# Four attentions and three feed-forward stages on one core: folding without a barrier, output folding dealt in front of the first tiles

## The chip, the core and the metric

The program runs as one kernel on one core of a Trainium2 chip. Its time is the device time of one execution in microseconds (us). The core has TensorE (PE, matmuls), VectorE (DVE), ScalarE (ACT), GpSimd (POOL) and SyncE (SP, which issues the DMAs). Each engine works through its own list of instructions in order; where one engine needs another's result it waits on a semaphore.

## What is computed

The input x is 2 x 1024 rows of 256. It goes through four pairs of attention and feed-forward, each with a residual and a layer normalisation in front. The keys and values of every attention are a context of 77 rows per batch:

```python
x = x + L0_xattn(layernorm(x), ctx, ctx, fside, mask, ...)   # 16 heads of 64, scores times fside
x = x + L0_ffn(layernorm(x), ...)                            # 16 experts and a shared one
x = x + L1_xattn(layernorm(x), ctx, ctx, ...)                # 16 heads of 64, no bias, no mask
x = x + L1_ffn(layernorm(x), ...)
x = x + L2_xattn(layernorm(x), ..., ctx, ...)                # additive: tanh(text + feature) . w
x = x + L2_ffn(layernorm(x), ...)                            # 8 experts, weights by zone
x = x + L3_xattn(layernorm(x), ctx, ctx, mask, ...)          # 16 heads of 16
x = x + L3_ffn(layernorm(x), ...)                            # weights and activations quantised
```

In short names the stages are a0, f0, a1, f1, a2, f2, a3, f3. f1, a2 and f2 run interleaved and are called the middle here.

## The kernel before

**Folding.** With only 77 keys, an attention never makes queries or values of its own. For each of a0, a1 and a3 the kernel first folds the weights (`attention`, from L319). TensorE makes the K and V products of the context (`pe_kv`, L419), each head group of 128 rows in a bank of its own, and VectorE writes them, with bias and scale, into block-diagonal matrices BDK and BDV (`dve_kv`, L436); GpSimd clears BDV before that (`pool_zeros`, L432). The scale stands in the tile `group`, which VectorE scales first (L437). Where there is a bias, VectorE then works it into WqT (L459 to L462). After that come fourteen fold jobs (`pe_fold`, L472): four A jobs, A = Wq BDK, and ten VO jobs, VO = BDV Wo, two row blocks each. ScalarE copies each result out of PSUM (`act_fold`, L505), and VectorE makes the low part of A, and in a1 and a3 of VO, that three-pass matmuls need (`dve_fold`, L528). Job i waits for the copy and the low part of job i-2, since two sets of three banks are used in turn. In a3 `dve_fold` also takes the four extremes of f3's weights (`extremes`, L266) and makes its scales (L548 to L556). Then the first tile's statistics (L577) and a barrier over all engines (L587).

**Tiles.** 16 tiles of 128 queries follow as a pipeline: each engine's body is called with a step t and works on tile t minus a lag. TensorE (`pe_main`, L649) turns the normalised input of tile t, makes the scores of tile t-1 in three groups, and turns the probabilities and multiplies them by VO for tile t-3. ScalarE (`act_main`, L925) normalises (a1, a3), copies, and takes exponentials (in a0 of tile t-1, in a1 and a3 of tile t-2). VectorE (`dve_main`, L752) takes maxima or, in a0, multiplies by the factors fside and adds the mask (tile t-3), makes the low part of the input (tile t-2), sums exponentials (tile t-4) and adds the output to x (tile t-6). GpSimd (`pool_main`, L1039) subtracts maxima and divides by sums. The first LEAD steps are written out, the others are a loop of two steps. SyncE loads the weights of the next stage and, in a0, the factors and masks, two tiles of factors at a time (`sp_side_late`, L634; `load_weights_after`, L219). In a3 the tile steps also prepare f3: ScalarE scales its weights (`scale_weights`, L983), VectorE rounds them (`round_weights`, L872).

**The middle.** Its work is cut into four chunks of 512 rows. A planner written by hand (L1715 to L1790) gives each piece of work a due time with `put(at, name, chunk, index)`; the list is sorted by time, and every engine takes its pieces in that order. In a chunk a2 has 40 groups of tanh (ScalarE) and rho (TensorE), 20 pairs of them; then rho is turned (`turn_rho`), VectorE does softmax, gate and update (`soft`, `dots`, `apply`), and f2's input is normalised and turned (`put_normalise(3, ...)`). f2's sixteen pieces `up3` and `down3` of a chunk are spread over the next chunk's 40 steps, from `F3(c)` on:

```python
put_normalise(3, c, A + 5.4, 0.5)
...
    at = F3(c) + 2.5 * m
    put(at, "up3", c, m)
    ...
    put(at + 5.1, "down3", c, m)
```

Of the kernel before, what the change touches and what calls it, by code (L numbers as in the profile page):

```python
# [15 lines left out]
F32 = mybir.dt.float32  # L16
# [4 lines left out]
ALU = mybir.AluOpType  # L21
# [69 lines left out]
def build(nc, d, only=range(8)):  # L91
    ctx = ExitStack()
    with ctx:
# [225 lines left out]
        def attention(L):  # L319
# [29 lines left out]
            F = Region(shared, weights_at[n][0])  # L349
# [59 lines left out]
            if early:  # L409
                parts["sync"].append(lambda eng: load_weights_after(n, eng))  # L410
                assert F.at <= weights_at["f3_"][0]

# [5 lines left out]

            def pe_kv(eng):  # L419
                for i in range(2 * nm):  # L420
# [3 lines left out]
                    if i >= 4:  # L424
                        eng.wait_ge(kv_taken, kv0 + i - 3)
                    for kt in range(KT):
                        ins = eng.matmul(bank(i % 4, 0, B * S2), w[:, kt, P * m:P * m + P], ctxT[:, kt, :],
                                         start=kt == 0, stop=kt == KT - 1)
# [6 lines left out]

            def dve_kv(eng):  # L436
                eng.tensor_scalar(group[:, 1, :], group[:, 0, :], L.scale, None, ALU.mult).then_inc(prep, 1)  # L437
# [3 lines left out]
                for i in range(2 * nm):  # L441
                    m, v = i % nm, i // nm
                    if i == nm:
                        eng.wait_ge(v_weights_loaded, v_until[n])
                        eng.wait_ge(zeros_made, done0 + 1)
                    eng.wait_ge(kv_ready, kv0 + i + 1)
                    for b in range(B):
                        src = bank(i % 4, b * S2, S2).unsqueeze(1).broadcast_to([P, g, S2])
# [5 lines left out]
                if L.biased:  # L454


                    eng.wait_ge(weights_loaded, loads_until[n])
                    for m in range(nm):
                        ins = eng.tensor_scalar(wqT[:, m, 1:D], wqT[:, m, 1:D], wqT[:, m, 0:1], None, ALU.subtract)  # L459
                    ins.then_inc(prep, 1)  # L460
                    eng.wait_ge(prep, prep0 + 2)
                    eng.tensor_copy(wqT[:, :, 0], bq[:]).then_inc(prep, 1)  # L462
# [3 lines left out]
            jobs = [("A", b, kt) for b in range(B) for kt in range(KT)]  # L466
            jobs += [("VO", b, r) for b in range(B) for r in range(0, NR, 2)]

            def is_split(kind):
                return kind == "A" or L.split_out  # L470

            def pe_fold(eng):  # L472
                eng.wait_ge(kv_taken, kv0 + 2 * nm)
# [4 lines left out]
                for i, (kind, b, k) in enumerate(jobs):  # L478
                    if i >= 2:

                        eng.wait_ge(fold_taken, fold0 + i - 1)
                        if is_split(jobs[i - 2][0]):
                            eng.wait_ge(fold_lo_taken, lo0 + sum(is_split(j[0]) for j in jobs[:i - 1]))
                    b0 = 3 * (i % 2)
                    if kind != "VO":
                        for off, h0, h1 in BANKS:
                            for m in range(nm):
                                lo, hi = max(h0 * S2, m * seg), min(h1 * S2, (m + 1) * seg)
                                if lo < hi:
                                    o = b0 * BANK + off + lo - h0 * S2  # L490
                                    ins = eng.matmul(psum[:, o:o + hi - lo], wqT[:, m, P * k:P * k + P], BDK[:, b, m, lo - m * seg:hi - m * seg],
                                                     start=True, stop=True)
                    else:
                        for r in (k, k + 1):
                            rows = P if r < NR - 1 else RLAST
                            ms = [m for m in range(nm) if m * seg < P * r + rows and (m + 1) * seg > P * r]
                            for m in ms:
                                c = P + P * r - m * seg
# [2119 lines left out]
```

## Time and profile before

| | us |
|---|---|
| median of 3 runs | 1650.44 (1647.56 to 1653.11) |
| the profiled execution | 1647.74 |
| its span | 1645.8 |
| TensorE busy | 1429.8 (87%) |
| VectorE busy | 1066.8 (65%) |
| ScalarE busy | 850.2 (52%) |
| GpSimd busy | 374.4 (23%) |

By the profile a0 runs from 0 to 233 us (its folding until 52), f0 to 491, a1 to 683 (folding until 540), the middle to 1368, a3 to 1565 (folding until 1414), f3 to 1646. In the rows, L281 to L283 are the three passes of a split matmul, L491 the A jobs, L499 the VO jobs, L693 the turning of probabilities, L1826 the turning of normalised input in the middle, L1869 rho, L1877 the turning of rho, L1918 down3. A line of the timeline merges neighbours of one kind: start, duration from first to last, engine, line, operation, output and input, shape, count; in brackets how long the engine was idle before it and what ended that. PEclk is the granted clock of TensorE as a share of full speed.

### The profile page before, as it was taken

The numbers are of one execution on the slowest core, as the hardware profiler recorded it, in microseconds if no ns is written. First come the engines' busy times: TensorE is split into PE (matmuls) and PEld (weight loads), VectorE is DVE, ScalarE is ACT, GpSimd is POOL, SyncE is SP. The second block draws the span as 40 slices with busy tenths as digits, with TensorE's granted clock in tenths as the row PEclk, the third lists the DMA queues.
The fourth block names the chain that finished last, engine by engine and source line by source line (L and its number), as shares of the span: only waits on it lengthen the run. The fifth ranks groups of instructions, "written<-read, shape, count | busy, mean of one in ns | idle before, by whom it ended". The sixth has DMA issues, their size and how long they took to land.

```text
span 1645.8 us, 23602 instructions
## 1 busy us (share of the span) xinstructions
PE 1429.8 (87%) x7864; PEld 1089.2 (66%) x7864; DVE 1066.8 (65%) x2403; ACT 850.2 (52%) x1583; POOL 374.4 (23%) x310
## 2 busy tenths in 40 slices
PE   6799968999987799877889999899899796699975
PEld 5677856888876698765335556565556684588942
DVE  4688866765676577622665766565655556699966
ACT  1466643222212555422987896786785112455575
POOL 1344343222221365411010000000000000266610
PEclk9899989999999899988999999999999899799998
DMA  8433120000000200040000000000000001000001
GB/s 251 156 78 77 31 103 1 1 1 0 0 0 1 76 1 0 9 177 0 1 1 1 1 1 1 1 1 1 1 1 0 1 1 56 0 1 1 0 1 52
DMA packets 33402, 44.60 MB, mean 27 GB/s; under 512 B 11779, under 2 KB 29317, under 8 KB 30758
## 3 DMA queue, kind: packets, MB, share of 16 engines
q1 hardware_dynamic: 33318, 43.51, 8.0%
q8 instruction: 49, 0.80, 0.2%
q14 instruction: 35, 0.29, 0.1%
HBM read 41.41 MB, written 2.10 MB: 26 GB/s over the span
## 4 chain that ended last, share of the span: by engine, by line
PE 42%; issue 27%; DVE 17%; ACT 8%; POOL 5%; DVEq 1%; POOLq 0%; DMA 0%; ACTq 0%; SPq 0%
PE psum L281 8%; PE psum L282 7%; PE psum L283 7%; PE psum L1869 4%; PE psum L1918 4%; POOL f_h_lo L1429 3%; PE psum L1848 3%; PE psum L693 2%; DVE a_sm L779 2%; ACT a_ring L1959 2%; DVE a_sc L823 1%; ACT a_ring L1966 1%; PE psum L711 1%; ACT a_pr L1030 1%; PE psum L1858 1%
## 5 line engine op out<-in xcount | busy, mean ns | idle before, releaser
L1966 ACT ACTIVATE a_ring<-a_fT,a_txt 128x512 f32<-128x512 f32 x306 | 194.2, 712 | 2.8 <-PE psum L1869 2.8
L2149 DVE TENSOR_SCALAR a_ring<-a_fT,a_txt 128x512 f32<-128x512 f32 x310 | 128.8, 482 | 86.0 <-PE psum L1869 85.5
L1959 ACT ACTIVATE a_ring<-a_ring 128x2048 f32<-128x2048 f32 (+1 forms) x80 | 146.8, 1855 | 32.9 <-DVE a_ring L2149 32.6
L1869 PE MATMUL psum<-a_ring,a_wide 128*32 128x512 f32 x1232 | 153.5, 602 | 8.5 <-ACT a_ring L1959 6.5
L1053 POOL TENSOR_TENSOR a_pr<-a_pr,a_rs 128x1232 f32<-128x1232 f32 x48 | 108.0, 2250 | 201.7 <-DVE a_rs L783 201.7
L2015 POOL TENSOR_TENSOR rstd<-ve,mhalf 128x4 f32<-128x4 f32 x12 | 13.0, 1085 | 553.7 <-DVE ve L2104 553.7
L281 PE MATMUL psum<-a_A,a_lnT 128*128 (+2 forms) x288 | 115.9, 402 | 20.8 <-DVE a_lnT_lo L834 20.1
L1918 PE MATMUL psum<-f_wd,m_h 128*128 128x256 f32 x512 | 121.1, 379 | 0.3 <-DVE x L2229 0.2
L936 ACT ACTIVATE a_pT<-psum 128x512 fp32r<-128x512 f32 (+1 forms) x144 | 65.4, 487 | 95.1 <-PE psum L693 94.6
L281 PE MATMUL psum<-a_VO,a_pT 128*128 (+1 forms) x320 | 95.1, 297 | 14.6 <-DVE a_pT_lo L768 12.9
L1918 PEld LDWEIGHTS psum<-f_wd,m_h 128*128 128x128 f32 x512 | 96.8, 189 | 16.4 <-issue 0.6
L283 PE MATMUL psum<-a_A,a_lnT_lo 128*128 (+2 forms) x288 | 104.8, 364 | 0.0
L282 PE MATMUL psum<-a_A_lo,a_lnT 128*128 (+2 forms) x288 | 104.7, 363 | 0.0
L1429 POOL TENSOR_TENSOR f_h_lo<-f_h,f_h_hi 128x512 fp32r<-128x512 f32 x48 | 63.8, 1328 | 169.2 <-ACT f_h_hi L1397 169.2
L1408 ACT ACTIVATE f_th<-psum 128x512 f32<-128x512 f32 x48 | 28.7, 598 | 133.3 <-PE psum L283 133.3
L281 PE MATMUL psum<-m_lnT,f_wg_hi 128*128 128x512 f32 x192 | 91.2, 475 | 6.7 <-DVE m_lnT_lo L2118 4.2
L1869 PEld LDWEIGHTS psum<-a_ring,a_wide 128*32 128x32 f32 x1232 | 33.7, 109 | 92.8 <-issue 62.1
L282 PE MATMUL psum<-a_VO_lo,a_pT 128*128 (+1 forms) x320 | 90.0, 281 | 0.0
L283 PE MATMUL psum<-a_VO,a_pT_lo 128*128 (+1 forms) x320 | 89.9, 281 | 0.0
L779 DVE TENSOR_REDUCE a_sm<-a_pr 128x16 f32<-128x1232 f32 (+1 forms) x48 | 61.2, 1274 | 29.8 <-ACT a_pr L1030 14.9
L2229 DVE SCALAR_TENSOR_TENSOR x<-psum,f_cw,x 128x256 f32<-128x256 f32 x128 | 54.1, 478 | 40.1 <-PE psum L1918 40.1
L693 PE MATMUL psum<-ident,a_pr 128*128 128x128 f32 x480 | 71.2, 281 | 9.7 <-POOL a_pr L1053 9.7
(327 smaller groups left out, 3736.8 us busy)
## 6 DMA issues: line engine op xcount, KB each, us to landing
a_fs<-in_fside SPq DMA_DIRECT2D x8, 1232.0 KB, 7.1
a_mk<-in_mask SPq DMA_DIRECT2D x4, 616.0 KB, 9.1
a_wk<-in_a_Wk SPq DMA_DIRECT2D x2, 1024.0 KB, 4.9
a_wv<-in_a_Wv SPq DMA_DIRECT2D x2, 1024.0 KB, 7.3
a_wqT<-in_a_WqT SPq DMA_DIRECT2D x2, 1024.0 KB, 9.3
a_wo<-in_a_Wo SPq DMA_DIRECT2D x2, 1024.0 KB, 11.2
x<-in_x SPq DMA_DIRECT2D x2, 1024.0 KB, 13.7
f_wg<-in_f_wg SPq DMA_DIRECT2D x1, 2048.0 KB, 8.5
```

Source lines behind the costliest of these rows:

```text
L281: eng.matmul(out, w_hi, v_hi, start=start, stop=False, skip_group_check=True)
L282: eng.matmul(out, w_hi, v_lo, start=False, stop=False, skip_group_check=True)
L283: return eng.matmul(out, w_lo, v_hi, start=False, stop=stop, skip_group_check=True)
L693: ins = eng.transpose(psum[0:rows, o:o + P], pr[i][:, P * r:P * r + rows], ident[:])
L779: eng.tensor_reduce(sm[:, i, h0:H], pr[i][:, h0 * S2:HK].rearrange("p (h k) -> p h k", k=S2), AX, ALU.add).then_inc(s["sum_steps"], 1)
L1053: eng.tensor_tensor(v, v, rs[:, i, :].unsqueeze(2).broadcast_to([P, H, S2]), ALU.mult).then_inc(s["probs_done"], 1)
L1429: eng.tensor_tensor(h_lo[m % 4][:], h[m % 2][:], h_hi[m % 4][:].bitcast(F32), ALU.subtract).then_inc(lo_done, 1)
L1869: ins = eng.matmul(bank(RHO)[32 * q:32 * q + 32], wide[:, e, 31 - r:63 - r], ring[i % RING][:, q, :], start=k == 0, stop=r == last and e = ...
L1918: ins = eng.matmul(bank(O0 + q // 2, D * (q % 2), D), h[j % 4][:, P * q:P * q + P], d3[:, k, :], start=k % 2 == 0 and q % 2 == 0, stop=k % ...
L1959: eng.activation(to[:, 0:len(ts), :], to[:, 0:len(ts), :], ACT.Tanh).then_inc(tanh_done, 1)
L1966: ins = eng.activation(to[:, q, :], fT[c % 2][:, e, :], ACT.Tanh, bias=txt[:, e, col:col + 1])
L2149: ins = eng.tensor_scalar(ring[i % RING][:, q, :], fT[c % 2][:, e, :], txt[:, e, col:col + 1], None, ALU.add)
```

## The change

1. **Memory.** BDK and BDV lie at the upper end of the free memory, so that the tile buffers do not overlap them. The loads of the next stage's weights in a0 and a1 wait until TensorE has done all fold jobs, and GpSimd's tile work in a0 waits for all K and V products.
2. **K and V products.** The V products use banks 6 and 7 alone, two deep. The scaling of `group` is ScalarE's. In a3 the bias goes into WqT ahead of the V half; in a0 it stays behind it.
3. **A jobs.** They wait for the K half and the biased WqT only. The statistics and the normalisation of tile 0 stand inside the A part of `dve_fold` and `act_fold`. In a3 three of the four extremes stand there too, two of them ahead of the low parts; the fourth is in VectorE's tile step 3 and the scales in step 4.
4. **VO jobs.** No barrier between folding and tiles. Batches (0, 1), (2, 3, 4), (5, 6, 7), (8, 9) are dealt out at the start of the tile steps 0 to 3 of TensorE and ScalarE, ahead of the scores, with one bank for each job (6 and 5 in turn); their low parts lie in VectorE's steps 2 to 5. Job v waits for the copy (and low part) of job v-2; from job 1 on all low parts of A must be done. The first product of tile 0 waits for all of VO.
5. **a3.** LEAD is 12 instead of 8; weight scaling moves from the steps 0 to 4 to the steps 4 to 8, rounding from 6 and 7 to 8 and 10.
6. **The planner of the middle.** F3(c) is 1.6 later, the normalisation of f2's input, the logits and the last two down3 of a chunk get other times. At the second and third chunk's end TensorE's order goes from `up3 13, down3 11, turn_rho, up3 14, down3 12, rho 0-3, up3 15, down3 13, rho 4-5, turn, turn, logits, up3 0, down3 14` to `turn_rho, up3 13, down3 11, rho 0-3, up3 14, down3 12, rho 4-5, up3 15, down3 13, turn, down3 14, rho 6-7, turn, down3 15, logits, up3 0`.

The core of the diff:

```diff
-            F = Region(shared, weights_at[n][0])
+            blocks_end = min(weights_at[o][0] for o in (n, "f3_"))
+            F = Region(blocks_end - B * nm * (2 * seg + 2 * P) * 4, blocks_end)
...
+            def kv_bank(i):
+                return i % 4 if i < nm else 6 + i % 2
...
+            def act_group(eng):
+                eng.wait_ge(k_weights_loaded, k_until[n])
+                eng.activation(group[:, 1, :], group[:, 0, :], ACT.Copy, scale=L.scale).then_inc(prep, 1)
...
             def dve_kv(eng):
-                eng.tensor_scalar(group[:, 1, :], group[:, 0, :], L.scale, None, ALU.mult).then_inc(prep, 1)
                 if not L.biased:
                     eng.memset(kvb[:], 0.0).then_inc(prep, 1)
...
                     if i == nm:
+                        if L.biased and not L.fside:
+                            bias_in_weights(eng)
...
             def pe_fold(eng):
-                eng.wait_ge(kv_taken, kv0 + 2 * nm)
+                eng.wait_ge(kv_taken, kv0 + nm)
...
+            def pe_fold_out(eng, batch):
+                if batch[0] == 0:
+                    eng.wait_ge(kv_taken, kv0 + 2 * nm)
+                for v in batch:
+                    kind, b, k = jobs[NA + v]
+                    if v >= 1:
+                        eng.wait_ge(fold_taken, fold0 + NA + max(v - 1, 0))
+                        eng.wait_ge(fold_lo_taken, lo0 + NA + (max(v - 1, 0) if L.split_out else 0))
...
             def dve_fold(eng):
+                if not L.fside:
+                    take_statistics(eng, 0, 0)
+                if early:
+                    extremes(eng, 0)
+                    extremes(eng, 1)
+                for i, (kind, b, k) in enumerate(jobs[:NA]):
...
+                    if early and i == 1:
+                        extremes(eng, 2)
+                    if L.fside and i == 0:
+                        eng.wait_ge(x_loaded, 16 * B)
+                        take_statistics(eng, 0, 0)
+                    if L.fside and i == 2:
+                        normalise_tile(eng, 0, 0)
...
-            barrier()
...
                 def sp_side_late(eng):
+                    eng.wait_ge(fold_ready, ready0 + len(jobs))
                     load_weights_after(n, eng)
...
+                            if not has_before(T, 1):
+                                eng.wait_ge(fold_lo_taken, lo0 + NA)
...
+                        if k == 0 and not has_before(T, 1):
+                            eng.wait_ge(fold_taken, all_taken)
+                            eng.wait_ge(fold_lo_taken, all_lo)
...
+                    if isinstance(t, int) and t < len(BATCHES):
+                        pe_fold_out(eng, BATCHES[t])
                     scores(0)
...
+                    if isinstance(t, int) and 2 <= t < 2 + len(BATCHES):
+                        dve_fold_out(eng, BATCHES[t - 2])
+                        if early and t == 3:
+                            extremes(eng, 3)
+                        if early and t == 4:
+                            weight_scales(eng)
...
+                    if isinstance(t, int) and t < len(BATCHES):
+                        act_fold_out(eng, BATCHES[t])
                     take_scores(0)
...
             def F3(c):
-                return 40 * (c + 1) + 8
+                return 40 * (c + 1) + 9.6
...
-                put_normalise(3, c, A + 5.4, 0.5)
-                put(A + 7.4, "logits", c)
-                put(A + 7.6, "tanh_logits", c)
+                put_normalise(3, c, A + 5.0, 1.1)
+                put(A + 9.2, "logits", c)
+                put(A + 9.4, "tanh_logits", c)
...
-                    put(at + 5.1, "down3", c, m)
+                    put(at + {NG3 - 2: 3.2, NG3 - 1: 1.6}.get(m, 5.1), "down3", c, m)
```

## Rows read from the trace of the kernel before

**Rows 1.** The chain that ended last, whole span: shares by engine.
```profile
PE 42%; issue 27%; DVE 17%; ACT 8%; POOL 5%; DVEq 1%; POOLq 0%; DMA 0%; ACTq 0%; SPq 0%
```

**Rows 2.** Busy time by stretch (its columns first): a1's folding.
```profile
core 0: us, PE busy (x) PEld busy (x) DVE busy (x) ACT busy (x) POOL busy (x), PEclk, DMA share, GB/s
...
491.00:540.00 49.00, 35.63 (x197) 30.88 (x196) 30.80 (x71) 12.48 (x33) 5.93 (x3) 0.97 0.00 1
```

**Rows 3.** Timeline of VectorE, a0: last low part of A, multiplications of tiles 1, 2.
```profile
start us, us, engine line op out<-in xcount [idle before <-releaser]
...
35.97 1.57 DVE L536 TENSOR_TENSOR a_A_lo<-psum,a_A 128x462 fp32r<-128x462 f32 x3 [0.53 <-ACT a_A L513]
...
65.83 0.58 DVE L805 TENSOR_TENSOR a_sc<-psum,a_fs 128x462 f32<-128x462 f32 x1
...
75.68 0.58 DVE L805 TENSOR_TENSOR a_sc<-psum,a_fs 128x462 f32<-128x462 f32 x1
```

**Rows 4.** Timeline of TensorE, a0: output folding, first scores.
```profile
37.69 13.62 PE L499 MATMUL psum<-a_wo,a_BDV 128*128 128x256 f32 x62 [0.56 <-DVE a_A_lo L536]
...
54.77 0.48 PE L281 MATMUL psum<-a_A,a_lnT 128*128 128x462 f32 x1 [0.99 <-DVE a_lnT_lo L834]
```

**Rows 5.** Timeline of ScalarE, a0: table load, last exponentials of tile 0.
```profile
25.78 1.28 ACT L513 ACT_TABLE_LOAD   x1 [25.78 <-PE psum L491]
...
61.79 2.85 ACT L965 ACTIVATE a_pr<-a_sc,a_mx 128x77 f32<-128x77 f32 x10
```

**Rows 6.** Timeline of SyncE's queue, a0: factors of tile 4 and later.
```profile
73.37 41.26 SPq L389 DMA_DIRECT2D a_fs<-in_fside  x3
```

**Rows 7.** DMA issues of 40 to 130 us: KB each, median us to landing.
```profile
a_fs<-in_fside SPq DMA_DIRECT2D x3, 1232.0 KB, 7.5
...
f_wu<-in_f_wu SPq DMA_DIRECT2D x1, 1536.0 KB, 12.8
```

**Rows 8.** Timeline of GpSimd, a1's folding: the clearing.
```profile
492.54 5.57 POOL L433 MEMSET a_BDV<- 128x6560 f32 x1 [3.18 <-DVEq L154]
```

**Rows 9.** Timeline of VectorE, a1: group scaling, last low part, tile 0's maximum.
```profile
492.65 5.48 DVE L437 TENSOR_SCALAR a_group<-a_group 128x2 f32<-128x2 f32 x1 [0.22 <-DVEq L154]
...
519.69 1.57 DVE L536 TENSOR_TENSOR a_A_lo<-psum,a_A 128x462 fp32r<-128x462 f32 x3 [0.53 <-ACT a_A L513]
...
549.33 1.44 DVE L795 TENSOR_REDUCE a_mx<-a_sc 128x16 f32<-128x1232 f32 x1 [0.23 <-ACT a_sc L949]
```

**Rows 10.** Timeline of TensorE, a1: A fold, scores of tiles 0, 1, turning.
```profile
508.32 4.47 PE L491 MATMUL psum<-a_BDK,a_wqT 128*128 128x154 f32 x32 [1.18 <-DVE a_BDV L450]
...
543.28 0.75 PE L281 MATMUL psum<-a_A,a_lnT 128*128 128x462 f32 x1 [0.93 <-DVE a_lnT_lo L834]
...
549.15 0.48 PE L281 MATMUL psum<-a_A,a_lnT 128*128 128x462 f32 x1 [0.32 <-DVE a_lnT_lo L834]
...
558.50 1.97 PE L693 MATMUL psum<-ident,a_pr 128*128 128x128 f32 x8 [3.66 <-POOL a_pr L1053]
```

**Rows 11.** Timeline of TensorE, a3: A fold, first scores.
```profile
1379.26 6.38 PE L491 MATMUL psum<-a_BDK,a_wqT 128*128 128x462 f32 x16 [7.91 <-DMA f_b<-in_f_b]
...
1418.24 0.75 PE L281 MATMUL psum<-a_A,a_lnT 128*128 128x462 f32 x1 [0.93 <-DVE a_lnT_lo L834]
```

**Rows 12.** Timeline of VectorE, a3: the first of the extremes.
```profile
1396.76 2.27 DVE L270 TENSOR_REDUCE s<-f_w 128x8 f32<-128x2048 f32 x1
```

**Rows 13.** Timeline of TensorE, middle: turning of rho, of f2's input.
```profile
1015.62 0.60 PE L1877 MATMUL psum<-ident,a_rhoT 128*128 128x128 f32 x4
...
1031.90 0.66 PE L1826 MATMUL psum<-ident,m_lnx 128*128 128x128 f32 x4 [1.03 <-DVE m_lnx L2112]
```

**Rows 14.** Busy time by stretch: two ends of chunks in the middle.
```profile
1030.00:1042.00 12.00, 6.58 (x29) 4.31 (x20) 7.02 (x16) 6.37 (x10) 0.43 (x1) 0.72 0.00 1
...
1276.00:1292.00 16.00, 7.10 (x23) 5.06 (x22) 8.73 (x25) 2.36 (x4) 1.01 (x1) 0.68 0.00 0
```

**Rows 15.** TensorE's waits, 905 to 1368: us in total, times, longest us.
```profile
PE psum L1826 <- DVE m_lnx L2112: 9.5, 5, 5.1
...
PE psum L1869 <- ACT a_ring L1959: 0.7, 1, 0.7
```

**Rows 16.** TensorE's waits, 683 to 905: us in total, times, longest us.
```profile
PE psum L1869 <- ACT a_ring L1959: 5.8, 7, 1.3
```

More of the change, by code:

```diff
@@ L477, in pe_fold @@
                     eng.wait_ge(bo_loaded, 16)
-                for i, (kind, b, k) in enumerate(jobs):
+                for i, (kind, b, k) in enumerate(jobs[:NA]):
                     if i >= 2:
                         eng.wait_ge(fold_taken, fold0 + i - 1)
-                        if is_split(jobs[i - 2][0]):
-                            eng.wait_ge(fold_lo_taken, lo0 + sum(is_split(j[0]) for j in jobs[:i - 1]))
+                        eng.wait_ge(fold_lo_taken, lo0 + i - 1)
                     b0 = 3 * (i % 2)
[L485 to L498, printed above, removed]
-                                ins = eng.matmul(psum[0:rows, (b0 + r - k) * BANK:(b0 + r - k) * BANK + D],
-                                                 BDV[:, b, m, c:c + rows], wo[:, m, :],
-                                                 start=m == ms[0], stop=m == ms[-1])
@@ new lines, in pe_fold @@
+                    for off, h0, h1 in BANKS:
+                        for m in range(nm):
+                            lo, hi = max(h0 * S2, m * seg), min(h1 * S2, (m + 1) * seg)
+                            if lo < hi:
+                                o = b0 * BANK + off + lo - h0 * S2
+                                ins = eng.matmul(psum[:, o:o + hi - lo], wqT[:, m, P * k:P * k + P], BDK[:, b, m, lo - m * seg:hi - m * seg],
+                                                 start=True, stop=True)
@@ L502, in pe_fold @@
                     ins.then_inc(fold_ready, 1)
             parts["tensor"].append(pe_fold)
+            VO_BANKS = (6, 5)
+            all_taken = fold0 + len(jobs) + (1 if L.split_out else 0)
+            all_lo = lo0 + NA + (len(jobs) - NA + 1 if L.split_out else 0)
+            def pe_fold_out(eng, batch):
[6 more added lines that the diff above has]
+                        eng.wait_ge(fold_lo_taken, lo0 + NA + (max(v - 1, 0) if L.split_out else 0))
+                    for r in (k, k + 1):
+                        rows = P if r < NR - 1 else RLAST
+                        ms = [m for m in range(nm) if m * seg < P * r + rows and (m + 1) * seg > P * r]
+                        for m in ms:
+                            c = P + P * r - m * seg
+                            ins = eng.matmul(bank(VO_BANKS[v % 2], D * (r - k), D)[0:rows], BDV[:, b, m, c:c + rows], wo[:, m, :],
+                                             start=m == ms[0], stop=m == ms[-1])
+                    ins.then_inc(fold_ready, 1)
@@ new lines, in attention, with act_fold_out @@
+            parts["scalar"].append(act_fold)
+            def act_fold_out(eng, batch):
+                for v in batch:
+                    kind, b, k = jobs[NA + v]
+                    o = VO_BANKS[v % 2]
+                    eng.wait_ge(fold_ready, ready0 + NA + v + 1)
+                    if k + 1 < NR - 1:
+                        ins = eng.activation(VO[:, b, k:k + 2, :].rearrange("p a n -> p (a n)"), bank(o), ACT.Copy)
+                    else:
+                        eng.activation(VO[:, b, k, :], bank(o, 0, D), ACT.Copy)
+                        to = last_VO[0:RLAST, b, :] if L.split_out else VO[0:RLAST, b, k + 1, :]
+                        ins = eng.activation(to, bank(o, D, D)[0:RLAST], ACT.Copy)
@@ L602, in attention @@
                 pT = [M2(n + f"pT{i}", [P, NR, P]) for i in range(2)]
[L603 to L608 removed]
+            LEAD = 12 if early else 6
             if early:
```

174 lines of the change are left out of this document (89 added, 85 removed).

## The prediction

> **What bounds the kernel now.** I read the chain of waits first, then the stages, then each stage's timelines. On the chain [rows 1] TensorE has 42%, but 27% is "issue", time in which an engine waits for nothing that the profile shows, and VectorE has 17%: no single engine is the bound, each stage has its own. The stages [rows 2] show where TensorE is poorly used: it works 35.63 of the 49 us in which a1 folds its weights. So a change to the foldings is worth what it takes off the serial way to the first tile's scores, less what it gives back inside the tile loop; a change to the middle's order is worth only the holes that it fills.
>
> **a0.** Now: K and V products, A jobs, their low parts until 37.54 [rows 3], then ten VO jobs, 62 of whose matmuls take 13.62 us until 51.3 (0.22 each, about 1.5 us a job), barrier, statistics, and the first scores at 54.77, 3.5 us later [rows 4]. The change keeps the A jobs where they are: they wait for the biased WqT, which in a0 stays behind the V half. It takes three things off the way.
> - ScalarE's first use moves from the first A copy to the scaling of the group tile. The table load of 1.28 us, now between the first fold matmuls and their copy [rows 5], falls beside the K products: A ends 1.28 earlier, at 36.26.
> - The first tile's scores stand at step 1, so they need only batches 0 and 1, five jobs. Job 0 runs beside the last A low parts, jobs 1 to 4 after them: 4 x 1.5 = 6.0.
> - Barrier, statistics and normalisation, the 3.5 us, lie beside the A fold.
>
> First scores at 36.26 + 6.0 = 42.3, that is 12.5 earlier. Given back: jobs 5 to 9 (7.5 us) stand ahead of the scores of tiles 1 and 2, and the copy that frees job 7's bank is queued on ScalarE behind tile 0's exponentials, whose last group of ten takes 2.85 us [rows 5]. VectorE sets a0's tile loop (from 65.83 to 75.68, 9.85 us a tile [rows 3]), so only part of that shows; the nearest row is that of 2.85 us. I take 2.5; bounds 0 and 6. **a0: -10 (6 to 12).**
>
> SyncE's loads for f0 are moved past job 9 (in TensorE's step 3, about 61), and the factors of tiles 4 and 5 are queued behind them. These are requested at 73.37 now [rows 6]; the slowest big f0 weight lands 12.8 us after its issue and a factor load takes 7.5 [rows 7]. 61 + 12.8 + 7.5 = 81, and tile 4's multiplication, at 75.68 + 2 x 9.85 = 95 now, comes at about 85. I cost it at nothing, under 4 us of cover; if that is gone it is a few microseconds once. Of the other waits, those of GpSimd's tile memsets and of the V products (two banks deep) end before VectorE's WqT step, and cost nothing.
>
> **a1.** VectorE's scaling of a 128x2 tile takes 5.48 us, because GpSimd clears BDV from 492.54 for 5.57 us: it ends when the clearing ends [rows 8, 9]. Moved to ScalarE it is off VectorE, which then begins with a memset of 128x16. Whether that memset and the first products run beside the clearing, the trace does not show for this place: bounds 0 and 5.4 us gained. I take 5.4, since the products read PSUM and one SBUF tile, and only the scaling among the rows shows a block. The Trainium skill (SBUF — State Buffer, "SBUF: two separate sides") says that VectorE and GpSimd share one port pair, held for a whole instruction, and that VectorE takes it only in a two-port mode or with two SBUF inputs; by that the whole 5.4 comes off, and if the memset did count the term would be 0.
>
> Everything behind it moves up by these 5.4, and A, which waits for the K half alone, starts some 0.5 us ahead of the last V product: 502.4 instead of 508.32 [rows 10], -5.9. A's last low part ends now at 521.26 [rows 9], then at 515.4. Jobs 1 to 4 follow, 6.0 as in a0 and 0.7 for low parts that they wait for: scores at 522.1 instead of 543.28 [rows 10], 21.2 earlier. Given back: job 7 stands ahead of tile 1's scores and waits for a low part that VectorE does at its step 4, behind tile 0's maximum, which ends 7.5 us after the first scores [rows 9]. With low parts and job 7 itself that is some 10 us after them, where tile 1 started 5.9 after them [rows 10]; two more jobs precede tile 2. TensorE's hole of 3.66 us ahead of tile 0's turning [rows 10] absorbs some. I take 4.2; bounds 0 and 9. **a1: -17 (12 to 21; 7 with the clearing still in the way).**
>
> **a3.** The WqT step comes ahead of the V half, so A could start some 5 us before 1379.26 [rows 11]. But two of the four extremes (2.27 us each [rows 12]) now stand ahead of A's low parts on VectorE, and the first waits for f3's weights, whose last part lands about 1379 [rows 11]. 1379.3 + 4.5 = 1383.8, then two low parts of 1.57, a third extreme, two more with waits for their copies: A ends at about 1394. Jobs 1 to 4 as in a1, 6.7: scores at 1400.7 instead of 1418.24 [rows 11], 17.5 earlier. Given back as in a1, where part is absorbed, and the fourth extreme lies in the tile loop: 4; bounds 1.5 and 9. Weight scaling and rounding move by a few steps at the same price on the same engines: nothing; where ScalarE's cover went, 1.2 us a step. **a3: -13.5 (8 to 16).**
>
> **The middle.** At a chunk's end TensorE turns rho at 1015.62, VectorE works until x is ready for f2 at 1031.90, 16.3 us later [rows 13], and TensorE runs out of work: in 12 us it is busy 6.58, at a granted clock of 0.72, a mix of the levels 1.2 and 2.4 GHz, which costs another 0.28 x 6.58 = 1.8 [rows 14]. The ends before and after it are alike, and the last has 8.9 of idle in 16 us, with 2.3 from the clock [rows 14]: 25 us of idle and 8 of clock in all. The new order keeps up3 13 to 15 and down3 14 and 15 for after the turning of rho, and lets two rho pairs lie between the two turnings: about 19 us of work then lies over VectorE's 16.3. Between the second turning and the logits one down3 covers half of the wait, and some 1.4 stays open at each of the first three ends; the first gains less, because ScalarE's order there puts tanh ahead of the copies. The last has no next chunk, its work is only moved, and I give it 1. -4 -6 -5.5 -1: **middle: -16.5 (8 to 22).**
>
> **Sum.** -10 -17 -13.5 -16.5 = -57. The profiled execution took 1647.7, so 1590.7; the median is 2.7 higher, so 1594. Bounds: -34 to -71.
>
> **The rivals.**
> - *The middle gains nothing*: f2's input is VectorE's chain, and filling TensorE could only move the wait into the next chunk. For: 9.5 us of TensorE's waits end with that chain's last step [rows 15]. Against: TensorE has work queued behind each end that needs nothing of it. Attention alone: -40.5, 1610.
> - *The dealt jobs give all back*: they hold TensorE until VectorE's step, so the tile loop ends as if they were ahead of it. What stays is table load and start-up in a0 (5), the earlier A and start-up in a1 (10), start-up in a3 (5), and the middle: -36.5, 1614. For: in-order queues, with a wait at nearly every job. Against: tile 0's softmax leaves TensorE idle anyway [rows 10].
> - *The clearing blocks a1's products too*: 5.4 less, 1599.
> - *Slower*: f2's up3 and down3 are put 1.6 later against rho, so TensorE reaches each rho pair before ScalarE has its tanh, as it does ahead of 905, where seven such waits take 5.8 us, 1.3 at most [rows 16]. At the 60 pairs of the last three chunks the mean of 0.83 gives 50 us, against 40.5 gained in the attentions: 1660 (up to 1688). It decides once ScalarE runs behind TensorE. Against: after 905 TensorE waited so once, 0.7 us [rows 15].
> - *It does not do what it says*: job 1 waits for all low parts of A, and tile 0's product for all of VO; if these waits kept the old order, the time is unchanged, 1648 to 1652.
>
> **How the numbers follow.** My forecast, with its bounds, 0.76; middle nothing 0.08; all given back 0.07; clearing blocks 0.04; slower 0.03; unchanged 0.02. The predicted time is that of the first, 1594. The range runs from 1580, the best bound, to 1618, which takes in the first four cases. A measurement of this kernel can tell about 0.3%, 5 us, from no change: faster 0.95, same 0.02, slower 0.03.
>
> **What would show it.** The first scores of a0 at 42.3, those of a1 and a3 about 21 and 17.5 earlier counted from each stage's start; no block of 5 us at a1's first VectorE instruction; VO jobs lying between the scores of tiles 0 to 2, with a TensorE wait ahead of job 7 of some 4 us in a1; TensorE's idle time at the second and third chunk's end under 2 us, and its clock not falling there. I am wrong if the steady tiles' period grows in any attention, if f0's load starves tile 4 of its factors, or if TensorE waits on tanh in the middle.

## The result, and the profile after the change

| us | before | after |
|---|---|---|
| time, median | 1650.74 | 1605.12 |
| from, to | 1647.56, 1653.11 | 1602.08, 1607.44 |
| profiled execution, its span | 1647.74, 1645.8 | 1602.08, 1599.9 |
| a0 and f0 | 484.7 | 475.9 |
| a1 | 204.6 | 187.7 |
| middle | 671.9 | 662.6 |
| a3 and f3 | 276.8 | 265.3 |

The ratio is 0.9721 (95% interval 0.9703 to 0.9739): 45.6 us faster. The forecast was 1594, with a range of 1580 to 1618. A stage counts from TensorE's first product in it to that of the next; the last ends with the span.

The stages after the change, by busy time per stretch (length, then busy time of each engine, then the granted clock, DMA share and GB/s):

```profile
core 0: us, PE busy (x) PEld busy (x) DVE busy (x) ACT busy (x) POOL busy (x), PEclk, DMA share, GB/s
8.36:484.26 475.90, 433.40 (x2269) 367.43 (x2269) 333.81 (x687) 192.89 (x585) 159.74 (x114) 0.96 0.18 56
484.26:671.95 187.69, 174.75 (x1156) 159.08 (x1156) 128.08 (x280) 95.84 (x203) 87.97 (x67) 0.98 0.05 17
671.95:1334.57 662.62, 604.61 (x3160) 386.07 (x3160) 380.63 (x953) 415.79 (x541) 22.66 (x18) 0.97 0.03 12
1334.57:1599.90 265.33, 209.78 (x1280) 171.08 (x1280) 214.22 (x464) 141.88 (x236) 99.11 (x102) 0.92 0.05 17
```

TensorE's timeline after the change (start, length, engine, line, operation, and in brackets the idle time ahead of it with what ended it), for a0, a1, one end of the middle, and a3:

```profile
24.58 7.45 PE L501 MATMUL psum<-a_BDK,a_wqT 128*128 128x154 f32 x32 [3.26 <-DVE a_wqT L453]
...
40.58 1.97 PE L523 MATMUL psum<-a_wo,a_BDV 128*128 128x256 f32 x8 [1.81 <-DVE a_A_lo L566]
...
46.73 0.56 PE L281 MATMUL psum<-a_A,a_lnT 128*128 128x462 f32 x1
...
56.65 1.59 PE L523 MATMUL psum<-a_wo,a_BDV 128*128 128x256 f32 x6 [2.97 <-ACT a_VO L546]
...
494.94 4.36 PE L501 MATMUL psum<-a_BDK,a_wqT 128*128 128x154 f32 x32
...
515.80 0.56 PE L281 MATMUL psum<-a_A,a_lnT 128*128 128x462 f32 x1
...
523.16 1.53 PE L523 MATMUL psum<-a_wo,a_BDV 128*128 128x256 f32 x6 [0.40 <-DVE a_VO_lo L586]
...
533.31 1.09 PE L756 MATMUL psum<-ident,a_pr 128*128 128x128 f32 x8 [0.80 <-POOL a_pr L1115]
...
1006.95 0.60 PE L1888 MATMUL psum<-ident,m_lnx 128*128 128x128 f32 x4
1009.84 3.23 PE L1980 MATMUL psum<-f_wd,m_h 128*128 128x256 f32 x8 [2.29 <-DVE x L2291]
...
1366.54 0.56 PE L281 MATMUL psum<-a_A,a_lnT 128*128 128x462 f32 x1
...
```

Counted from each stage's start, the first scores come at 38.4, 31.5 and 32.0 us; before it was 46.9, 50.7 and 49.3 [rows 4, 10, 11]. The output-folding matmuls (L523) now lie on both sides of them. Tile 0's turning in a1 starts 49.0 after the stage's start, before 66.0 [rows 10].

VectorE's timeline after the change, for a0, a1 and the same end of the middle:

```profile
33.42 1.57 DVE L566 TENSOR_TENSOR a_A_lo<-psum,a_A 128x462 fp32r<-128x462 f32 x3 [0.63 <-ACT a_A L534]
...
38.87 1.57 DVE L566 TENSOR_TENSOR a_A_lo<-psum,a_A 128x462 fp32r<-128x462 f32 x3 [1.05 <-ACT a_A L534]
...
89.95 0.64 DVE L873 TENSOR_TENSOR a_sc<-psum,a_fs 128x462 f32<-128x462 f32 x1 [0.18 <-issue]
...
484.41 0.07 DVE L457 MEMSET a_kvb<- 128x16 f32 x1 [0.25 <-DVEq L154]
485.17 4.66 DVE L470 SCALAR_TENSOR_TENSOR a_BDK<-psum,a_kvb,a_group 128x154 f32<-128x154 f32 x16 [0.69 <-PE psum L433]
...
533.80 2.21 DVE L590 TENSOR_TENSOR a_VO_lo<-a_last_VO,a_VO 80x512 fp32r<-80x512 f32 x1
...
1008.22 0.69 DVE L2180 TENSOR_TENSOR m_lnT_lo<-psum,m_lnT 128x512 fp32r<-128x512 f32 x1 [2.47 <-ACT m_lnT L2006]
1008.83 1.65 DVE L2291 SCALAR_TENSOR_TENSOR x<-psum,f_cw,x 128x256 f32<-128x256 f32 x4
```

GpSimd's, for a1:

```profile
484.26 5.57 POOL L439 MEMSET a_BDV<- 128x6560 f32 x1 [3.31 <-DVEq L154]
...
533.22 2.25 POOL L1120 TENSOR_TENSOR a_sc<-a_sc,a_mx 128x1232 f32<-128x1232 f32 x1
```

The clearing still takes 5.57 us, and VectorE's memset and its sixteen K products lie beside it. The attentions came near the forecast. The middle did less: 9.3 us in this profile where 16.5 were forecast, and the experiments below make it less still. Its waits after the change (who waited, for whom: us in total, times, longest), from 875 to 1334:

```profile
PE psum L1980 <- DVE x L2291: 7.1, 4, 2.3
PE psum L1920 <- ACT a_lnT L1998: 5.1, 2, 3.0
PE psum L281 <- DVE m_lnT_lo L2180: 4.4, 1, 4.4
PE psum L1939 <- DVE a_rhoT L2216: 2.4, 3, 0.8
PE psum L1888 <- ACT a_lnT L1998: 1.6, 2, 0.8
PE psum L1931 <- ACT a_ring L2021: 1.2, 1, 1.2
PE psum L1888 <- DVE m_lnx L2174: 0.7, 1, 0.7
```

The wait for f2's input, 9.5 us before [rows 15], is 0.7. Two others stand in its place: 7.1 us of down products (L1980) waiting for VectorE's addition to x, and 5.1 of features (L1920) waiting for ScalarE's copy. The two timelines show the first: at 1007.5 TensorE is through with the turning, and the down products of expert 7 want the bank that expert 6's addition (L2291) has not read yet; VectorE takes that addition after the low part (L2180), which waits for a ScalarE copy until 1008.22.

### The profile page after: what moved, and what is told of

The parts are those of the page before. It is cut to its first block and busy times, and to the rows that moved or that the text cites. A ratio compares the mean times of both kernels' runs of the same rounds, so it can differ in the third digit from the quotient of the medians.

```text
span 1599.9 us, 23186 instructions
## 1 busy us (share of the span) xinstructions
PE 1422.5 (89%) x7864; PEld 1083.7 (68%) x7864; DVE 1056.7 (66%) x2384; ACT 846.4 (53%) x1562; POOL 375.1 (23%) x310
## 5 line engine op out<-in xcount | busy, mean ns | idle before, releaser
L1980 PE MATMUL psum<-f_wd,m_h 128*128 128x256 f32 x512 | 123.6, 385 | 7.2 <-DVE x L2291 7.1
L1980 PEld LDWEIGHTS psum<-f_wd,m_h 128*128 128x128 f32 x512 | 97.4, 192 | 24.0 <-issue 8.4
L281 PE MATMUL psum<-a_VO,a_pT 128*128 128x256 f32 (+1 forms) x320 | 96.7, 302 | 15.6 <-DVE a_pT_lo L836 14.5
L1470 ACT ACTIVATE f_th<-psum 128x512 f32<-128x512 f32 x48 | 28.8, 600 | 133.3 <-PE psum L283 133.2
L2291 DVE SCALAR_TENSOR_TENSOR x<-psum,f_cw,x 128x256 f32<-128x256 f32 x128 | 54.4, 478 | 56.0 <-PE psum L1980 55.9
L283 PE MATMUL psum<-a_VO,a_pT_lo 128*128 128x256 f32 (+1 forms) x320 | 91.4, 286 | 0.0
L282 PE MATMUL psum<-a_VO_lo,a_pT 128*128 128x256 f32 (+1 forms) x320 | 91.2, 285 | 0.0
L777 PE MATMUL psum<-a_VO,a_pT 128*128 (+3 forms) x320 | 77.5, 390 | 3.0 <-ACT a_pT L1003 3.0
```

Of the source, the lines that this page charges most:

```text
L281: eng.matmul(out, w_hi, v_hi, start=start, stop=False, skip_group_check=True)
L282: eng.matmul(out, w_hi, v_lo, start=False, stop=False, skip_group_check=True)
L283: return eng.matmul(out, w_lo, v_hi, start=False, stop=stop, skip_group_check=True)
L777: ins = eng.matmul(bank(5 + i, 0, D), pT[i][0:rows, r, :], v, start=r == 0, stop=r == NR - 1)
L1980: ins = eng.matmul(bank(O0 + q // 2, D * (q % 2), D), h[j % 4][:, P * q:P * q + P], d3[:, k, :], start=k % 2 == 0 and q % 2 == 0, stop=k % ...
```

## The experiments

**What the planner's numbers are worth.** The changed kernel with the middle's numbers of before, then the kernel before with the new numbers alone:

```diff
-                return 40 * (c + 1) + 9.6
+                return 40 * (c + 1) + 8
...
-                put_normalise(3, c, A + 5.0, 1.1)
-                put(A + 9.2, "logits", c)
-                put(A + 9.4, "tanh_logits", c)
+                put_normalise(3, c, A + 5.4, 0.5)
+                put(A + 7.4, "logits", c)
+                put(A + 7.6, "tanh_logits", c)
...
-                    put(at + {NG3 - 2: 3.2, NG3 - 1: 1.6}.get(m, 5.1), "down3", c, m)
+                    put(at + 5.1, "down3", c, m)
```

> The changed kernel with the planner's numbers of before (third feed-forward 8 after the segment's end, normalising at 5.4 in steps of 0.5, logits at 7.4 and 7.6, the last two down products at 5.1); everything else as changed. Theory: the stages add, and the numbers are worth the 9.3 us by which the middle went from 671.9 to 662.6 us: the middle is back at 671 to 673, the time 1614, ratio to before 0.978. The forecast's own term (16.5) would give 1621.6. Rival: the numbers are worth nothing and the middle is shorter because the attentions hand over differently: 1605, middle 662 to 664.

> The kernel before with the planner's new numbers alone; its attentions as before. Theory: the middle falls from 671.9 to 661 to 664, the time from 1650.7 to 1641.4 (ratio 0.994), and the first feed-forward stays at 258.7 us, which is a second sample of that length. The forecast's term would give 1634. Rival (the numbers give nothing by themselves): 1650.7. If the first feed-forward is as short as after the change (256.1) here too, its 2.6 us are spread between runs and not the change.

The first took 1607.12 (0.9726, 0.9709 to 0.9744), the second 1649.58 (0.9993, 0.9983 to 1.0002). The attentions alone are thus worth 45 us (0.0274 x 1650), the planner's numbers 1 to 2, against 9.3 in the first pair of profiles. Both were timed again side by side:

> The changed kernel, unchanged: a second profile and three more times. Theory: the middle's length differs between executions by where the granted clock falls, so that the 9.3 us by which one profile of it beat one profile with the old numbers is mostly such spread; the second profile's middle lies at 664 to 669 and the time at 1604 to 1607. Rival: the middle is the same to 0.5 us each time (662.6), and what the numbers gain there is lost in the last attention and feed-forward: then that stretch differs from 265.3 and not the middle.

> The changed kernel, unchanged, beside the same with the old planner's numbers, to size what the numbers give. Theory from the times so far (the numbers alone on the kernel before gave a ratio of 0.9993; the changed kernel without them 0.9726 against 0.972 with them): 1 to 3 us, so 1602 to 1605 here and a middle of 662 to 667 in the profile. By the forecast the kernel with the old numbers is 16.5 slower, by the first pair of profiles 9.

> The changed kernel with the planner's old numbers again. Theory: 1 to 3 us above the changed kernel of this call, 1604 to 1607, its middle between 668 and 672. By the forecast's term 1619 to 1621.

The changed kernel took 1602.43 (0.9718, 0.9701 to 0.9736) and 1603.09 (0.9717, 0.9704 to 0.9731), with the old numbers 1604.38 (0.9726, 0.9712 to 0.9739). By these times the numbers are worth 1 to 3 us, and as the intervals overlap, nothing is not excluded. The middle is 671.9 to 672.0 us in every profile with the old numbers. With the new ones and no other edit of the planner it is 662.6 once, 666.1 three times and 668.2 twice, with nearly the same waits. There it still looks like 6 us, but the profiled executions with the old numbers (1609.37 and 1608.63) were the slowest of theirs, those of the changed kernel (1602.08, 1600.53 and 1601.59) the fastest or second fastest. TensorE's waits with the old numbers, from 877 to 1344, in the kernel of the second timing:

```profile
PE psum L1888 <- DVE m_lnx L2174: 9.5, 5, 5.1
PE psum L281 <- DVE m_lnT_lo L2180: 7.8, 3, 2.8
PE psum L1888 <- DVE m_lnT_lo L2180: 6.2, 4, 1.6
PE psum L281 <- ACT f_tlT L2045: 2.5, 1, 2.5
PE psum L1920 <- ACT a_lnT L1998: 1.4, 2, 0.7
```

With three small ones these are 29.0 us of waits; the list after the change sums to 22.5. One set of holes was exchanged for another, three quarters as large. Part of that the clock took back: TensorE was busy for 607.2 us with the old numbers, and for 608.5 in the changed kernel's second profile, with the same work.

**The new hole.** Expert 6's addition ahead of the low part:

```diff
-                        put(at + 6.2, "add3", c, m // 2)
+                        put(at + (5.5 if m == NG3 - 3 else 6.2), "add3", c, m // 2)
```

> The changed kernel with one edit: the addition of expert 6 stands ahead of the first low part of the normalised tiles in VectorE's order (put 0.7 earlier). Theory: the 2.3 us holes at 1009.8, 1139.2 and 1254.2 are the down products of expert 7 waiting for the bank of expert 6, which VectorE adds behind a low part that itself waits for ScalarE's copy; with the addition first each hole is under 0.8 us and the low part 0.6 later, so the middle goes from 662.6 to 656 to 659 and the time to about 1600. Rival: ScalarE bounds the segments, so TensorE hands the gain back at the features and at the first products of the next segment: middle 661 to 663, 1604 to 1605. Other rival: the low part becomes what is late and the logits wait by as much: the same figures, with a wait for the low part at the logits.

It took 1590.25 (0.9633, 0.9614 to 0.9651), 14 us under the changed kernel's 0.9718, far more than expected; the middle was 654.5. Its timeline at the same end, first VectorE's, then TensorE's:

```profile
1006.66 1.74 DVE L2291 SCALAR_TENSOR_TENSOR x<-psum,f_cw,x 128x256 f32<-128x256 f32 x4 [0.54 <-PE psum L1980]
1008.59 0.69 DVE L2180 TENSOR_TENSOR m_lnT_lo<-psum,m_lnT 128x512 fp32r<-128x512 f32 x1 [0.19 <-ACT m_lnT L2006]
```

```profile
1007.32 0.60 PE L1888 MATMUL psum<-ident,m_lnx 128*128 128x128 f32 x4
1007.76 1.89 PE L1980 MATMUL psum<-f_wd,m_h 128*128 128x256 f32 x8
```

The hole of 2.29 us is gone, and the eight products behind it take 1.89 us, not 3.23. The clock says why. Busy time over the same 9 us, with the columns of the stages above, first after the change, then here:

```profile
1007.00:1016.00 9.00, 6.71 (x35) 3.65 (x34) 3.63 (x7) 2.98 (x4) 0.00 (x0) 0.81 0.00 0
```

```profile
1007.00:1016.00 9.00, 8.69 (x51) 5.91 (x50) 5.74 (x12) 6.11 (x9) 0.00 (x0) 1.00 0.01 2
```

The granted clock is 0.81 and 1.00 (a mix of 1.2 and 2.4 GHz, and 2.4 throughout). But a hole has no fixed price. The eight products behind the three holes of 2.29 us took 3.23, 2.92 and 1.97 us in the first profile after the change and 3.04, 2.70 and 3.75 in the second; in the next experiment, which leaves these holes as they are, they took 1.97 each time. First the third hole of the second profile, then the first one of that experiment:

```profile
1252.30 3.75 PE L1980 MATMUL psum<-f_wd,m_h 128*128 128x256 f32 x8 [2.29 <-DVE x L2291]
```

```profile
1007.49 1.97 PE L1980 MATMUL psum<-f_wd,m_h 128*128 128x256 f32 x8 [2.29 <-DVE x L2291]
```

So the clock fell behind some of these holes and not behind others of the same length; no run shows what decides it. Over the whole middle the sum is plain, first the second profile, then the early addition:

```profile
669.36:1335.48 666.12, 608.51 (x3161) 388.60 (x3161) 380.82 (x953) 415.82 (x541) 22.61 (x18) 0.96 0.03 12
```

```profile
671.59:1326.13 654.54, 602.75 (x3161) 385.38 (x3161) 380.89 (x953) 415.80 (x541) 22.64 (x18) 0.97 0.03 12
```

Of the 11.6 us by which the middle is shorter, 5.8 are idle time (57.6 to 51.8), and 5.8 are busy time: the same 3161 matmuls ran at a higher clock. The expectation had counted the idle time alone. Neither rival holds: the features' waits stayed as they were, and no wait at the logits came.

**The weights' high and low parts**, which had moved along with f2's start, at their old times:

```diff
-                    put((F3(0) - 0.9 + 0.2 * j if k == 0 else F3(0) + 10 * k - 8 + j), "hi3", k, j)
-                    put((F3(0) - 0.8 + 0.3 * j if k == 0 else F3(0) + 10 * k - 7.5 + j), "lo3", k, j)
+                    put((F3(0) - 2.5 + 0.2 * j if k == 0 else F3(0) + 10 * k - 9.6 + j), "hi3", k, j)
+                    put((F3(0) - 2.4 + 0.3 * j if k == 0 else F3(0) + 10 * k - 9.1 + j), "lo3", k, j)
```

> The changed kernel with the high and low parts of the third feed-forward's weights at the planner's times of before (1.6 earlier than changed; they moved with the third feed-forward's start). Theory: at the first end the logits waited 4.4 us for a low part that stood behind the weights' low parts (1.22 us and four short operations) on VectorE, and at 959.6 the features waited 3.0 us for a copy that stood behind a weights' high part (1.05) on ScalarE; with the old times the first falls by 1.5 to 2.5 and the second by about 1: middle 659 to 660.5, time 1602. Rival: the copies are late because ScalarE's tanh of 1.9 us stands ahead of them in any case: middle 662 to 663, 1605.

1597.23 (0.9673, 0.965 to 0.9697), middle 660.7. The feature wait fell from 3.0 to 2.05 as expected, but the first end's hole of 4.4 only split into 2.0 and 2.6. VectorE's timeline there shows what stood ahead of the second low part (L2180) in place of the weights' parts: the addition of f1 and its statistics.

```profile
879.46 1.27 DVE L2190 TENSOR_TENSOR x<-x,psum 128x512 f32<-128x512 f32 x2
880.77 1.40 DVE L2154 BATCH_NORM_STATS2 stats<-x 128x6 f32<-128x256 f32 x4
882.09 0.67 DVE L2180 TENSOR_TENSOR m_lnT_lo<-psum,m_lnT 128x512 fp32r<-128x512 f32 x1
```

Against the second profile the middle is 5.4 us shorter. Only 1.0 of that is idle time, the edit's own doing; 4.4 is busy time (604.1 for 608.5), with the clock staying up behind the three holes that the edit did not touch. So most of the 7 us by which the time fell is the clock's, and whether the edit brought that about stays open.

**One number back, and all edits together.** `tail_old` takes only the last line of the first diff; `tail_best` has the two edits above and the addition `add1` of the last chunk 1.7 later:

```diff
-                put(F1(c) + 10 * F1_STEP[c] + 0.3, "add1", c)
+                put(F1(c) + 10 * F1_STEP[c] + (2.0 if c == NC - 1 else 0.3), "add1", c)
```

> The changed kernel with one of its planner's numbers as before: the last two down products again 5.1 after their up products, not 3.2 and 1.6; third feed-forward and normalising at the new times. Theory: the 2.3 us holes at the second to fourth end go, since the down products of expert 7 come behind the addition of expert 6 (8.3) and the low part, but the turning and the logits lose the work that stood between them: the waits for the two low parts come back (1.0, 1.6 and 2.8 in the old order), so the middle is within 3 us of the changed kernel's 662 to 666 and the time 1600 to 1607. Rival: this number alone spoils the new order; without it the middle falls as with the early addition (654.5) and the time to 1590.

> The changed kernel with three edits of the planner: expert 6's addition ahead of the first low part, the weights' high and low parts at the old times, and the last addition of the first feed-forward of the middle 1.7 later, behind the logits' low part. Theory: the first end's remaining 4.6 us (2.0 and 2.6) in the profile with the old weight times came from the addition and its statistics (1.27 and 1.40) ahead of the second low part; without them it falls to 2 to 2.5, so the time is 2 to 3 under the early addition alone (1590): 1587 to 1589, middle 650 to 653. Rival: the granted clock takes it back elsewhere, as with the two edits before (1592): 1590 to 1592.

The first took 1602.73 (0.9714, 0.9695 to 0.9733), its middle 670.8: the holes at expert 7 went and waits of 2.65, 2.64 and 2.77 us ahead of the logits came, so the number was not what spoiled the order. The second took 1587.52 (0.9615, 0.9595 to 0.9635), its middle 651.7. From 874 to 1323 TensorE's waits at the first end are these, 3.5 us for 4.4:

```profile
...
PE psum L1888 <- DVE m_lnT_lo L2180: 2.0, 1, 2.0
...
PE psum L281 <- DVE m_lnT_lo L2180: 1.5, 1, 1.5
```

It is 16 us faster than the changed kernel timed beside it (0.9615 against 0.9717) and the fastest here; against the early addition alone (0.9633) the intervals overlap.

**What the attentions' parts are worth.** All ten jobs in front (with the three job functions returning on an empty batch):

```diff
-            BATCHES = ((0, 1), (2, 3, 4), (5, 6, 7), (8, 9))
+            BATCHES = (tuple(range(10)), (), (), ())
```

> The changed kernel with all ten output-folding jobs of each attention in front of the first tile's turning in place of two, three, three and two ahead of the first four tiles; everything else as changed. Theory: eight more jobs of about 1.6 us stand ahead of the first scores, which come 12 to 14 us later in each attention (a1: 44 in place of 31.5 after its start), and 2 to 4 of it come back because the tiles aren't interrupted: 9 to 11 for each attention, 27 to 33 in all, time 1632 to 1638. Rival: the jobs between the tiles cost as much as they save, because the first softmax is what the first turning waits for: time 1605 to 1611.

1620.34 (0.9817, 0.98 to 0.9833), against 0.9718 for the changed kernel: dealing is worth 16 us, less than expected and more than the 0 to 6 of the rival. In a1 (from 489.7) the first scores come 42.4 us after the start, for 31.1 in the changed kernel's second profile:

```profile
513.43 8.00 PE L525 MATMUL psum<-a_wo,a_BDV 128*128 128x256 f32 x28 [1.91 <-DVE a_A_lo L570]
...
532.12 0.48 PE L281 MATMUL psum<-a_A,a_lnT 128*128 128x462 f32 x1 [2.24 <-DVE a_lnT_lo L908]
```

The scores are later by 9.1, 11.3 and 9.5 us in a0, a1 and a3, tile 0's turning by 7.5, 7.3 and 7.2, and the time is 5.4 longer for each attention: the tile loop takes back about half. Against the kernel before, a0 with f0 is 2.6 us shorter here, a1 10.0, and a3 with f3 10.4. That is what the rest of the change to the attentions gives: no barrier, A on the K half alone, scaling and table load out of the way. Of these only the scaling, next, was taken back by itself.

**The scaling back on VectorE in a1:**

```diff
-                eng.activation(group[:, 1, :], group[:, 0, :], ACT.Copy, scale=L.scale).then_inc(prep, 1)
+                if n != "a1_":
+                    eng.activation(group[:, 1, :], group[:, 0, :], ACT.Copy, scale=L.scale).then_inc(prep, 1)
...
+                if n == "a1_":
+                    eng.tensor_scalar(group[:, 1, :], group[:, 0, :], L.scale, None, ALU.mult).then_inc(prep, 1)
```

> The changed kernel with the scaling of the group matrix in the second attention back on VectorE, as a tensor_scalar ahead of its memset; in the other attentions it stays on ScalarE. Theory: that operation and GpSimd's clearing of 5.6 us stand in each other's way as before the change, so VectorE's products start 5 us later in that attention (its folding starts 15 to 16 us after the stage's start in place of 10.7), and the time is 1609 to 1610. Rival: what stood in the way was the memset of the biases or the clearing's later place, not the scaling: folding starts at 10.5 to 11.5, time 1605.

VectorE's timeline, and TensorE's first A fold:

```profile
482.72 5.48 DVE L458 TENSOR_SCALAR a_group<-a_group 128x2 f32<-128x2 f32 x1 [0.22 <-DVEq L154]
```

```profile
498.74 4.36 PE L504 MATMUL psum<-a_BDK,a_wqT 128*128 128x154 f32 x32
```

An operation on 128x2 elements takes 5.48 us again. Folding starts 16.1 us after the stage's start (482.6), against 10.7 and 11.7 in the changed kernel's first two profiles, the first scores come at 35.6 against 31.5 and 31.1, and a1 takes 190.0 against 185.7 to 187.7. The time, 1606.23 (0.9745, 0.9726 to 0.9764), is 4 us up by its middle; its interval overlaps the changed kernel's, so that the time alone does not show the 4 us, but the trace does.

**Four banks for a0's value products,** with the waits of `pe_kv` that belong to them, on top of the first two planner edits:

```diff
-                return i % 4 if i < nm else 6 + i % 2
+                return i % 4 if i < nm or L.fside else 6 + i % 2
```

> The changed kernel with three edits: the addition of expert 6 ahead of the first low part, the weights' high and low parts at their old times, and the value products of the first attention in four banks of PSUM as before the change (the tenth that the diff put in two). Theory: the first two add up to most of their 15 and 8 us, and the four banks bring the first attention's folding from 16.2 to about 14 us after its start and its first scores from 38.4 to about 36.5: time 1580 to 1585. Rival for the banks: the folding waits for WqT's load and not for the bias behind the value products: folding stays at 16.2. Rival for the middle: both edits shorten the same waits, and the time is 1588 to 1590.

1591.79 (0.9649, 0.9633 to 0.9665). The first fold products of a0, in the changed kernel's second profile and here:

```profile
23.54 7.16 PE L501 MATMUL psum<-a_BDK,a_wqT 128*128 128x154 f32 x32 [3.26 <-DVE a_wqT L453]
```

```profile
22.40 5.95 PE L501 MATMUL psum<-a_BDK,a_wqT 128*128 128x154 f32 x32 [3.82 <-DVE a_wqT L453]
```

Folding in a0 starts 14.3 us after the stage's start, against 15.7, and its first 32 products take 5.95 us against 7.16, at a granted clock of 0.74 against 0.61. The first scores come at 35.1 against 37.6, tile 0's turning at 56.0 against 58.4; a0 itself takes 215.6 against 216.3. So the two banks do cost 2.4 us on the way to the first turning, and little of it reaches a0's end. The two planner edits did not add up to more than the first alone (0.9633).

## Why the prediction was right about the attentions and wrong about the middle

The 45.6 us lie inside the range, 11 short of the forecast. By the times the attentions gave 45 (forecast 40.5) and the middle at most 3 (forecast 16.5). That the sum lies inside the range says nothing for the middle's term: the range reached to 1618 and took in a middle that gains nothing. And it was luck that the attentions gave 4.5 more than forecast, which made up for part of what the middle lacked. The profiles put the attentions at 39.6 (8.4, 17.1 and 14.1, with the old numbers in the middle). The execution profiled there was 4.2 slower than its kernel's median, and that of the kernel before 2 to 3 faster, which covers the gap to 45; what makes executions differ stays open.

- **a0, -10.** With f0 it is 8.8 shorter. The first scores are 8.6 us earlier, not 12.5, because A's low parts end 32.1 us after the stage's start (at 40.4), not 28.4 (36.26, from a start at 7.84): "V products (two banks deep) [...] cost nothing" was wrong. Folding starts 16.2 after the start, before 14.1, and its first products run at a granted clock of 0.59, before 0.76. With four banks the low parts end after 28.8. The statistics of tile 0 were rightly put at nothing: the low part behind them, at 33.42, waits 0.63 for ScalarE's copy. Jobs 1 to 4 took 6.15 us (forecast 6.0), and job 7 waited 2.97 behind the exponentials (2.85). The 2.5 to be given back show where they were expected: the reciprocals of the sums of tiles 0 and 1 lie 12.2 us apart on VectorE (57.14 and 69.38), 9.85 before. How much of it is left at the end the profiles do not tell: a0 alone is 6.2 us shorter in the first, 9.7 and 8.6 in the two later ones, and f0, whose code is the same, takes 256.1 in the first and 259.5 in the others. The weights behind job 9 starved no tile: tile 4's multiplication at 89.95 waited 0.18.
- **a1, -17.** Measured -16.9, and -18.9 and -18.8 in the two later profiles. The scaling cost what was read, and the memset and the products run beside the clearing. By the Trainium skill (SBUF — State Buffer, "SBUF: two separate sides") VectorE contends for the port pair that it shares with GpSimd only in a two-port mode, or with two SBUF inputs against a GpSimd operation that reads SBUF. The rows agree: 0.07 us for the memset beside the clearing, 4.66 for the sixteen products, which read PSUM and one SBUF tile, and 5.48 for the scaling. The scores are 19.2 earlier (21.2). Job 7 waited 0.40, not 4, so the loop gave back 2.3, not 4.2.
- **a3, -13.5.** Scores 17.3 earlier (17.5), the stage 11.5 shorter, and 13.8 and 13.9 in the two later profiles.
- **The dealt jobs.** The rival that they give all back is out: without dealing 16 us are lost, of 45. Nor did the steady tile's period grow: it is 10.1 us in a0, 8.8 in a1 and 9.0 in a3 behind the weight scaling, before and after.
- **The middle, -16.5.** This is the step that failed. The forecast set 19 us of work over VectorE's 16.3 and wrote "some 1.4 stays open" of the first three ends. It asked whether TensorE has enough work, not whether that work may run. The down products of expert 7, moved in among the turnings, need a bank that VectorE frees in its own order, and the planner's time of that addition was not moved along: a hole of 2.29 us at each of three ends, and a fallen clock behind most of them. The forecast's own sign, idle time under 2 us at the second and third end and no fall of the clock, did not come. Putting that addition earlier made the time 14 us shorter. The weights' parts and f2's first pieces did move along, as they hang on the same F3: they put ScalarE's copy for the features behind one more operation (3.0 for 0.7 at the second chunk). At the first end the same move and `add1` kept 4.4 us open where 4 were to be gained. The rival "the middle gains nothing" had the right outcome, with a chance of 0.08, but another reason: the wait for VectorE's chain did not move, it fell from 9.5 to 0.7 us, and other waits took its place.
- **The slower rival** is out: TensorE waited once for tanh after 875, 1.2 us (0.7 before [rows 15]).

With three further due times changed (`tail_best`) the middle is 20.3 us shorter than with the old numbers, 651.7 for 672.0, so the holes that the forecast wanted to fill were there.

## What to carry to other kernels

When work is moved into a hole, list for each piece what it needs (operand, bank, semaphore) and where the engine that supplies it has that in its own order; a piece that fits in time but waits on a bank only makes a new hole. Small set-up work on another engine, one scaling of 128x2 elements, can hold a stage by 5 us when it stands beside a long instruction of another engine, as the scaling beside the clearing. And work that is needed late (here output folding) can be dealt into the first tiles: about half of what it saves at the first scores reaches the end.

## What the runs showed of the hardware

- A hole on TensorE can cost more than its length, and not always: behind the same 2.29 us without work the next eight products took from 1.97 to 3.75 us, by whether the granted clock fell. Three such holes closed were worth 5.8 us of idle and 5.8 us of busy time.
- VectorE's subtraction of two SBUF tiles (L590, 80x512) took 2.21 us beside GpSimd's operation at 533.22, which reads two SBUF tiles as well, and 0.69 for the same subtraction before the change, with GpSimd idle.
- Stages of the same code differ between executions: a3 and f3 took 260.7 to 265.6 us, with the granted clock lower in other stretches, while the waits in the middle of the changed kernel's first two profiles agreed to 0.2 us. A profile of one execution sizes a wait well, and a stage only to a few microseconds.
